# Edge products split in two around the conversions, features of the third layer on ScalarE, and the fourth layer's own part ahead of the sums

**Trace summary.** One profiled execution on the slowest core, in us unless ns is written; L12 is line 12 of the kernel. 1 busy time (PEld: TensorE's weight loads), 2 busy tenths in 40 slices (PEclk: granted clock), 3 DMA queues, 4 the chain that ended last, 5 costly groups with the idle time before them and its releaser, 6 DMA issues.

```text
span 993.4 us, 19079 instructions
## 1 busy us (share of the span) xinstructions
PE 941.2 (95%) x7105; PEld 689.5 (69%) x7105; DVE 770.4 (78%) x1164; ACT 516.5 (52%) x882; POOL 92.8 (9%) x180
## 2 busy tenths in 40 slices
PE   8889999999999999999999998999979979999995
PEld 8457788888888888888887444555668855555552
DVE  7688899999999999999997786566457774666664
ACT  6476799888888889888887611111110001111110
POOL 4100010101001001010021000000004330000000
PEclk9889999999999999999999998999989999999998
DMA  4905175474666647547333235555555535666642
GB/s 173 125 11 75 10 104 81 46 100 74 57 85 86 65 66 100 82 43 108 42 55 144 111 126 206 197 188 186 188 177 203 206 104 181 211 212 211 210 151 63
DMA packets 39882, 120.79 MB, mean 122 GB/s; under 512 B 4604, under 2 KB 24597, under 8 KB 39701
## 3 DMA queue, kind: packets, MB, share of 16 engines
q1 hardware_dynamic: 27653, 97.94, 28.0%
q0 software_dynamic: 10944, 21.30, 23.4%
q10 hardware_dynamic: 1232, 0.85, 0.3%
HBM read 169.48 MB, written 14.50 MB: 185 GB/s over the span
## 4 chain that ended last, share of the span: by engine, by line
PE 44%; DVE 34%; issue 10%; ACT 7%; DVEq 1%; DMA 1%; POOL 0%; ACTq 0%; POOLq 0%
PE f_ya L1476 14%; PE f_ya L1414 12%; DVE f_wm L1660 9%; DVE f_gb L1661 7%; PE f_ya L1464 6%; DVE f_s_mat L1666 6%; ACT f_gb L1025 4%; DVE f_s_mat L1671 2%; PE f_ya L1250 2%; PE f_yb L1357 2%; PE f_yb L1385 2%; ACT f_s_mat L1035 2%; PE f_yb L1250 1%; PE f_yb L1299 1%; PE f_ya L1299 1%
## 5 line engine op out<-in xcount | busy, mean ns | idle before, releaser
L1299 PE MATMUL f_ya<-f_x_mat,f_s_mat 128*128 128x257 f16 x2028 | 334.5, 273 | 11.7 <-DVE f_s_mat L1671 6.9
L1299 PE MATMUL f_yb<-f_x_mat,f_s_mat 128*128 128x257 f16 x2028 | 333.2, 273 | 0.0
L1299 PEld LDWEIGHTS f_ya<-f_x_mat,f_s_mat 128*128 128x128 f16 x2028 | 193.3, 98 | 41.7 <-issue 17.5
L1299 PEld LDWEIGHTS f_yb<-f_x_mat,f_s_mat 128*128 128x128 f16 x2028 | 198.2, 98 | 24.9
L1025 ACT ACTIVATE f_gb<-f_e_tile,f_expc 128x256 f32<-128x256 f32 x338 | 139.7, 493 | 0.0
L1828 DVE SCALAR_TENSOR_TENSOR f_gb<-f_gb 128x1664 f32<-128x1664 f32 x52 | 97.5, 1886 | 26.5 <-DMA f_gb<-adj_dram 26.5
L1660 DVE TENSOR_TENSOR f_wm<-f_gb,f_a 128x1792 f32<-128x1792 f32 (+1 forms) x52 | 98.2, 1888 | 16.3 <-ACT f_gb L1025 14.5
L1035 ACT ACTIVATE f_s_mat<-f_wm 128x1792 f16<-128x1792 f32 (+1 forms) x52 | 82.7, 1590 | 49.4 <-DVE f_wm L1660 49.2
L1666 DVE SCALAR_TENSOR_TENSOR f_s_mat<-f_wm,f_s_mat 128x1792 f16<-128x1792 f32 (+1 forms) x52 | 98.4, 1892 | 6.0 <-ACT f_s_mat L1035 2.2
L1671 DVE SCALAR_TENSOR_TENSOR f_s_mat<-f_gb,f_s_mat 128x1792 f16<-128x1792 f32 (+1 forms) x52 | 98.0, 1885 | 0.2 <-issue 0.2
L1661 DVE SCALAR_TENSOR_TENSOR f_gb<-f_gb,f_a 128x1792 f32<-128x1792 f32 (+1 forms) x52 | 98.1, 1887 | 0.0
(11 more groups left out here) (184 smaller groups left out, 929.8 us busy)
## 6 DMA issues: line engine op xcount, KB each, us to landing
f_gb<-adj_dram SPq DMA_DIRECT2D x52, 832.0 KB, 5.5
f_a<-f_a_dram SPq DMA_DIRECT2D x23, 832.0 KB, 4.6
f_wm<-f_a_dram SPq DMA_DIRECT2D x16, 832.0 KB, 4.5
f_rows<-adj_dram POOLq DMA_DIRECT2D x24, 416.0 KB, 7.2
f_a<-adj_t_dram POOLq DMA_DIRECT2D x26, 224.0 KB, 9.9
f_a_dram<-f_a SPq DMA_DIRECT2D x26, 224.0 KB, 3.6
f_a<-adj_t_dram POOLq DMA_DIRECT2D x26, 192.0 KB, 8.3
f_a_dram<-f_a SPq DMA_DIRECT2D x26, 192.0 KB, 4.6
```

The source lines that it names most:

```text
L1299: return pe.matmul(bank[:, 0:F + 1], s_mat[:, j, side, i], x_mat[:, j, x_side, 0:F + 1], start=start, stop=stop)
```

**Old kernel.**

| what | value |
|---|---|
| median time of three runs | 993.16 us |
| profiled execution, its own time | 995.02 us |
| span of its trace | 993.4 us |
| TensorE busy | 941.2 us (95%) |
| VectorE busy | 770.4 us (78%) |
| ScalarE busy | 516.5 us (52%) |
| GpSimd busy | 92.8 us (9%) |
| 200 to 300 us: TensorE, VectorE, ScalarE busy | 97.20, 92.74, 89.35 us, clock 1.00 |
| 720 to 740 us: the same | 14.91, 10.77, 2.96 us, clock 0.95 |
| 740 to 780 us: the same | 38.55, 31.43, 0.00 us, clock 0.94 |
| 780 to 840 us: the same | 54.93, 39.87, 2.83 us, clock 0.97 |
| 960 to 994 us: the same | 22.77, 15.65, 3.44 us, clock 0.85 |

**Task.**

```python
def layer0(h):                       # attention, positive and negative
    e = leaky_relu(Wh1 + Wh2.T, 0.2) # Wh1, Wh2: columns from h @ W @ a
    p = softmax(where(adj > 0, e, -1e12), axis=1)
    n = -softmax(where(adj > 0, -e, -1e12), axis=1)
    return elu(concatenate([p @ h, n @ h], axis=1) @ wtrans)

def layer1(h):                       # normalized by the row sums' inverse roots
    return relu((d[:, None] * adj * d[None, :]) @ h @ W1 + b1)

def layer2(h):                       # signs of weights, step of features
    return relu(adj @ (maximum(sign(h), 0) @ sign(W2).T))

def layer3(h):
    s = h @ W3
    return (1 - t) * s + t * (adj @ s)

for layer in (layer0, layer1, layer2, layer3):
    x = x + layer(maximum(layernorm(x), 0))
```

**Patch.** Four places change.

- In the first layer ScalarE makes the first four products of the next chunk ahead of the two conversions of this one, and the others behind them. The half rows, one behind each chunk before, are now two behind the first chunk, one behind the second and one behind the third. VectorE takes the residual step of both tiles of a pair together, operation by operation, and at the end of the layer it puts low parts of the second layer's features between the small steps of the norm.
- In the third layer ScalarE makes the ReLU and the high part of the fourth layer's features that VectorE made (L1888, L1891); GpSimd makes the negative mean for it.
- The matrix checks: the second layer keeps 19 of its 25, two or four a group and none in the last two; the third layer takes ten, one behind each of the pairs 1 to 10, where it took four in two places. `CHECKS1` is 25.
- In the fourth layer the part of the sum that doesn't need TensorE's result, (1 - t) times the tile's own features, is made ahead of the wait for it, one step by ScalarE and one by VectorE; behind the wait stand two steps of VectorE, where one of ScalarE and three of VectorE stood.

```diff
@@ -574,2 +574,3 @@
         gv = sb("gv", [P, 2])
+        down = sb("down", [P, 2])
         gm = sb("gm", [P, 1])
@@ -725,4 +726,5 @@
         WEIGH_AT = (3, 4, 6, 8)
-        CHECK_AT = [range(4 * g + 1, 4 * g + 5) for g in range(GROUPS - 2)] + [range(0), range(4 * GROUPS - 7, CHECKS1)]
-        CHECK_LOADS = [range(4 * g + 2, 4 * g + 6) for g in range(GROUPS - 2)] + [range(4 * GROUPS - 6, 4 * GROUPS - 5), range(4 * GROUPS - 5, CHECKS1)]
+        CHECK_AT = (range(1, 3), range(3, 7), range(7, 11), range(11, 15), range(15, 19), range(0), range(0))
+        CHECK_LOADS = (range(2, 4), range(4, 8), range(8, 12), range(12, 16), range(16, 19), range(19, 20), range(0))
+        CHECKS2 = 19
         TURN_AT = {False: (7, 10, 13, 16), True: (12, 16, 20, 23)}
@@ -730,2 +732,4 @@
         LATE_AT = ({12: (0, 0), 20: (0, 1), 25: (1, 0)}, {3: (1, 1), 13: (2, 0), 20: (2, 1)})
+        EARLY = 4
+        ROWS_AT = ((0, 1), (2,), (3,), ())
         Z_AHEAD = (15, 19, 23, 26)
@@ -861,4 +865,2 @@
 
-                load_check(12, 1, CHECKS1)
-                load_check(13, 0, CHECKS1 + 1)
                 for q in range(1, PAIRS):
@@ -874,5 +876,5 @@
                         load_slot(q - PAIRS + 4)
-                    if q == 8:
-                        load_check(13, 1, CHECKS1 + 2)
-                        load_check(14, 0, CHECKS1 + 3)
+                    n = CHECKS2 + q
+                    if n < CHECKS1 + 4:
+                        load_check(n // 2, n % 2, n)
 
@@ -954,2 +956,3 @@
                         g.tensor_scalar(gv[:, p:p + 1], mv[:, p, 1:2], EPS, None, ALU.add).then_inc(gs, 1)
+                        g.tensor_scalar(down[:, p:p + 1], mv[:, p, 0:1], -1.0, None, ALU.mult).then_inc(rstdd, 1)
                         g.wait_ge(gs, 2 * t + 1)
@@ -1014,3 +1017,3 @@
 
-                def products(m, r, k, c):
+                def products(m, r, k, c, part=None):
 
@@ -1018,10 +1021,13 @@
                     n = NC * m + c
-                    if c == 0 and not (isinstance(m, int) and m == 0):
-                        a.wait_ge(e_here[r], 16 * (k + r))
-                    if not isinstance(n, int) or n >= 2:
-                        a.wait_ge(lo_done, 2 * n - 2)
-                    settle()
-                    for j in range(lo, hi):
+                    if part != 1:
+                        if c == 0 and not (isinstance(m, int) and m == 0):
+                            a.wait_ge(e_here[r], 16 * (k + r))
+                        if not isinstance(n, int) or n >= 2:
+                            a.wait_ge(lo_done, 2 * n - 2)
+                        settle()
+                    first, last = {None: (lo, hi), 0: (lo, lo + EARLY), 1: (lo + EARLY, hi)}[part]
+                    for j in range(first, last):
                         made = a.activation(blocks(gb, c)[:, j - lo, :], e_tile[:, r, :], ACT.Copy, scale=expc[:, 0, j:j + 1])
-                    made.then_inc(g_done, 1)
+                    if part != 0:
+                        made.then_inc(g_done, 1)
 
@@ -1102,2 +1108,6 @@
                     for c in range(NC):
+                        ahead = c < NC - 1 or not known or m < PAIRS - 1
+                        after = (m, r, k, c + 1) if c < NC - 1 else (m + 1, 1 - r, k + r, 0)
+                        if ahead:
+                            products(*after, 0)
                         if c == NC - 1:
@@ -1109,7 +1119,6 @@
                                 elu_exp(2 * m - 4 + p, p)
-                        if c < NC - 1:
-                            products(m, r, k, c + 1)
-                        elif not known or m < PAIRS - 1:
-                            products(m + 1, 1 - r, k + r, 0)
-                        add_row(m, r, c)
+                        if ahead:
+                            products(*after, 1)
+                        for n in ROWS_AT[c]:
+                            add_row(m, r, n)
                 all_pairs(a, pair)
@@ -1169,6 +1178,16 @@
 
+                for t in range(TILES):
+                    p = t % 2
+                    a.wait_ge(rstdd, 2 * t + 2)
+                    if t >= 2:
+                        a.wait_ge(x_ready[3], t - 1)
+                    a.activation(ubuf[:, p, :], xs[:, t, :], ACT.Relu, bias=down[:, p:p + 1]).then_inc(nrm, 1)
+                    a.wait_ge(nrm, 2 * t + 1)
+                    a.activation(x_layer[3][:, t, 0:F], ubuf[:, p, :], ACT.Copy, scale=cst[:, p:p + 1]).then_inc(nrm, 1)
+
                 def product(t, p, s):
-                    a.wait_ge(mm_done[3], t + 1)
-                    a.activation(tb[:, p * F:(p + 1) * F], quarter[2 * s + p][:, F:2 * F], ACT.Copy,
-                                 scale=t_scaled[:]).then_inc(tl_done[3], 1)
+                    if not (isinstance(t, int) and t < 2):
+                        a.wait_ge(z_done[3], t - 1)
+                    a.activation(tb[:, p * F:(p + 1) * F], x_layer[3][:, bass.ds(t, 1), F:2 * F].rearrange("p a f -> p (a f)"),
+                                 ACT.Copy, scale=omt_scaled[:]).then_inc(tl_done[3], 1)
 
@@ -1543,3 +1562,3 @@
 
-                def variances(step, lo, hi, scaled=False):
+                def variances(step, lo, hi, scaled=False, between=()):
 
@@ -1548,4 +1567,8 @@
                     step(v.scalar_tensor_tensor(far, far, 0.25, far, ALU.mult, ALU.mult))
+                    for j in between[:1]:
+                        low1(j, j + 1)
                     step(v.tensor_tensor(var, stats[:, lo:hi, 2], stats[:, lo:hi, 5], ALU.add))
                     step(v.scalar_tensor_tensor(var, var, 1.0 / F, far, ALU.mult, ALU.add))
+                    for j in between[1:]:
+                        low1(j, j + 1)
                     if scaled:
@@ -1701,13 +1724,18 @@
 
-                def elu(t, p):
+                def elu(m):
 
-                    xt = xs[:, bass.ds(t, 1), :].rearrange("p a f -> p (a f)")
-                    v.wait_ge(ex_done, t + 1)
+                    def rows_of(t):
+                        return xs[:, bass.ds(t, 1), :].rearrange("p a f -> p (a f)")
+                    v.wait_ge(ex_done, 2 * m + 2)
                     settle()
-                    v.scalar_tensor_tensor(w_res[:], z0[:, p, :], 0.0, xt, ALU.max, ALU.add).then_inc(xc, 1)
-                    v.wait_ge(xc, 2 * t + 1)
-                    v.scalar_tensor_tensor(xt, ex[:, p, :], -1.0, w_res[:], ALU.add, ALU.add).then_inc(x_done, 1)
-                    v.wait_ge(x_done, t + 1)
-                    settle()
-                    v.bn_stats(stats[:, bass.ds(t, 1), :], xs[:, bass.ds(t, 1), :]).then_inc(xc, 1)
+                    for p in range(2):
+                        v.scalar_tensor_tensor(z0[:, p, :], z0[:, p, :], 0.0, rows_of(2 * m + p), ALU.max, ALU.add).then_inc(xc, 1)
+                    for p in range(2):
+                        v.wait_ge(xc, 4 * m + 1 + p)
+                        settle()
+                        v.scalar_tensor_tensor(rows_of(2 * m + p), ex[:, p, :], -1.0, z0[:, p, :], ALU.add, ALU.add).then_inc(x_done, 1)
+                    for p in range(2):
+                        v.wait_ge(x_done, 2 * m + 1 + p)
+                        settle()
+                        v.bn_stats(stats[:, bass.ds(2 * m + p, 1), :], xs[:, bass.ds(2 * m + p, 1), :]).then_inc(xc, 1)
 
@@ -1715,3 +1743,3 @@
 
-                def row_sizes(run):
+                def row_sizes(run, between=()):
 
@@ -1724,3 +1752,5 @@
                     ln_step(v.tensor_scalar(has_one[:, lo:hi], rowsum[:, lo:hi], 0.0, 1.0 / SCALE, ALU.is_gt, ALU.mult))
-                    variances(ln_step, lo, hi)
+                    for j in between[:1]:
+                        low1(j, j + 1)
+                    variances(ln_step, lo, hi, between=between[1:])
 
@@ -1774,4 +1804,3 @@
                             if c == 1:
-                                for p in range(2):
-                                    elu(2 * m - 4 + p, p)
+                                elu(m - 2)
                         if known and m == PAIRS - 1 and c == 1:
@@ -1786,4 +1815,3 @@
                 low1(0, 4)
-                for p in range(2):
-                    elu(t + p, p)
+                elu(PAIRS - 2)
                 row_sizes(1)
@@ -1795,8 +1823,8 @@
                 low1(8, 12)
-                for p in range(2):
-                    elu(t + 2 + p, p)
-                row_sizes(2)
-                low1(12, 16)
+                elu(PAIRS - 1)
+                low1(12, 13)
+                row_sizes(2, (13, 14, 15))
+                low1(16, 18)
                 row_scales(2)
-                low1(16, TILES)
+                low1(18, TILES)
                 v.wait_ge(late_w, 64)
@@ -1832,3 +1860,2 @@
                     def product(t, p, s):
-                        v.wait_ge(mm_done[layer], t + 1)
                         y, z, tl = quarter[2 * s + p][:, 0:F], y_sb[:, p, 0:F], tb[:, p * F:(p + 1) * F]
@@ -1837,8 +1864,9 @@
                             hi = x_layer[3][:, bass.ds(t, 1), 0:F].rearrange("p a f -> p (a f)")
```

(30 more changed lines are left out.)

**Effect.** Run time went down by 2.9%.

| | before | after |
|---|---|---|
| median time | 993.08 us (4 runs) | 965.06 us (4 runs, 962.1 to 965.67) |
| ratio | | 0.9711, 95% interval 0.9684 to 0.9739 |
| profiled execution, its own time | 995.02 us | 965.67 us |
| span of its trace | 993.4 us | 964.0 us |
| TensorE busy | 941.2 us | 933.9 us |

What follows compares the result with a forecast made beforehand. TensorE, busy for 95% of the span, was taken to bound the kernel, with VectorE pacing it in the first layer. Gains of 6 + 1 + 6.5 + 3.6 + 3 + 1.1 = 21 us gave 972 us, 964 to 983 us in 8 of 10 cases.

Steps and rivals of the forecast that it cites:

- TensorE's idle time and its time at a low clock are all that can be won: Whole kernel: TensorE is busy for 95% of the span, so only its idle and lower-clock time can be won.
- The split gives 6 us in the first layer: First layer: ScalarE makes four products during VectorE's minimum, both waits shrink, TensorE reaches 97.5% to 99% busy; 6 us.
- Two half rows behind the first chunk delay a conversion: First layer: two half rows behind the first chunk delay one conversion a pair, so 6 us is counted, not all.
- The merged residual step and the interleaved norm give 1 us: First layer: merged residual steps and the norm interleaved at its end give another 1 us.
- The checks: No checks at the second layer's end frees the third's start, 6.5 us; spreading them helps its end, 3.6 us.
- The start of the third layer gives 6.5 us: Third layer's start: TensorE's 6.5 us stop, with VectorE held by checks whose data come late, goes.
- the slow clock behind this stop and the next: Lower granted clock after the stops at the third layer's start and end vanishes; an estimated 3 us.
- The end of the third layer gives 3.6 us: Third layer's end: spread checks and two norm steps on ScalarE remove TensorE's wait for features; 3.6 us.
- The end gives 1.1 us: Kernel's very end: one ScalarE step and one VectorE step leave the chain behind the last sum; 1.1 us.
- The way to the other side: Early products before high conversions hold VectorE up 0.8 us in each of 48 chunks: about 1017 us; slower, chance 0.05.

**Why the prediction was right in sum, and where its steps missed.**

The main cause of the gain, 993.08 to 965.06 us, is that VectorE no longer holds TensorE up in three places. In the first layer it came late with low parts of the edge weights, because it waited for products and took the residual step in dependent pieces: 13.3 us. In the second layer it sat in checks of the matrix whose data had not landed: 6.6 us, the slower clock behind the stop included. At the start of the third it did so again: 6.6 us, and 1.6 us of slower clock behind them. Another 3.6 us came from the second layer's first features, which VectorE now has ready in time. The forecast was 972 us, and 964 to 983 us was to hold it.

**TensorE's idle time and its time at a low clock are all that can be won.** Right. Between the traces its idle time fell from 52.2 to 30.1 us (span less busy time), and its busy time from 941.2 to 933.9 us with the same 7105 matmuls.

**The split gives 6 us in the first layer.** The mechanism was right, the size was not: this is the largest term that was mis-sized. The forecast left TensorE 97.5% to 99% busy in this stage; after the change it is busy all the time from 120 us to the stage's end. The change took 13.3 us off the stage; with the products in one piece and the half rows apart again and all else changed, 11.0 us of them came back (978.04 us), and with the split and the new places of the half rows alone 8.9 us were gained (985.09 us). The trace before told of 6.9 and 2.9 us of waits in the steady part, 9.8 us in 20 stops. The rest is in how they are read: matmuls that last 0.27 us start every 0.11 us, so a stop costs 0.16 us more than its idle time, 3.3 us in 20 stops and 13.1 us with the waits. The other kernels with stops left agree to within 0.3 us: 20 stops and 7.8 us of waits cost 11.0 us, 8 stops and 3.2 us cost 4.4 and 4.6 us.

**Two half rows behind the first chunk delay a conversion.** They do, VectorE waits 8.5 us for conversions in twelve waits, where it waited 2.2 us, but in the whole change this cost TensorE nothing: it is busy without a gap from 120 to 540 us.

**The merged residual step and the interleaved norm give 1 us.** Too small. With the residual steps apart again the first layer was 4.6 us longer and the time 970.9 us. Taking both tiles operation by operation shortens the six steps from 2.92 to 2.01 us, once a pair, on the engine that set the pace. With the products whole it is worth only 2.3 us (540.1 us before, 537.8 us with all of the change but the split). VectorE then waits 20.8 us for products where it waited 14.5 us, so it spends what it wins on waiting: either of the two makes the other worth more. The interleaved norm is worth 1.4 us of the second layer in one trace and nothing that the timed runs show.

**The checks.** The forecast counted them from the third layer on and left the second out; this is the step that failed by omission, and 10.3 us came from that layer. Four checks in the first group held VectorE while its group's low sums were due: TensorE stood still for 4.03 us, then ran at a granted clock of 0.50 from 599 to 604 us, the lower of its two levels (1.2 GHz). Matched matmul by matmul with the kernel after, the stop cost 4.2 us and the slow clock behind it 2.4 us, and the new places of the checks alone gave just these 6.6 us. The other 3.6 us lie at the layer's start: a wait of 2.3 us for features cost 2.5 us and the slow clock behind it 1.6 us, and 0.5 us came back later. With the checks moved alone all of that stayed, and the wait stayed with the split alone as well. With the whole change but for one part of the first layer's, a part of the wait came back, and the second layer was longer by 2.0 us (products whole), 1.5 us (residual steps apart) or 1.4 us (norm in one piece). So it takes all three, and they don't divide the 3.6 us into shares.

The Trainium skill, "TensorE: Matmul & The Clock Gate", section "What's actually happening", says that the clock is held at half rate unless the engine is active; the trace agrees, with 0.50 from 599 to 604 us at the end of a stop of 4 us and behind it.

**The start of the third layer gives 6.5 us.** Right: from the layer's first matmul to that of its fifth tile 20.0 us became 13.4 us. The slower clock behind it went too (0.88 from 740 to 760 us before): sixteen matmuls had started every 0.21 us in place of 0.11 us, which is 1.6 us. The forecast had put the slow clock behind this stop and the next at 3 us.

**The end of the third layer gives 3.6 us.** Wrong: TensorE still waits 3.2 us for the fourth layer's features, and the clock behind it is still low (0.83 from 782 to 792 us). The forecast took spread checks for free. A pair costs TensorE 52 matmuls of 0.109 us, 5.7 us, and VectorE, with a check in every pair, 6.32 us. So VectorE falls behind through the layer and ends it with a backlog, as before; from the fifth tile's first matmul to the layer's last the eleven pairs take 67.1 us in place of 64.0 us. Without stops and at the full clock they would take an estimated 62.4 us (572 matmuls of 0.109 us), so they lose 4.7 us now, where they lost 1.6 us to the slow clock. Three of the stops, 2.2 us of waits, the profile puts down to loads of the matrix; with the two steps of the norm back on VectorE these fell to one of 0.9 us, but the round grew to 6.57 us, the layer by 2.5 us, and the time was 967.87 us. So VectorE's round sets the pace. Of the 6.32 us 1.18 us is a wait for the features' high part on its way over GpSimd and ScalarE. Without it the round would be an estimated 5.1 us, shorter than TensorE's, so the handover is as much to blame as the check; no run took it out.

**The end gives 1.1 us.** Right: TensorE's last wait fell from 2.21 to 1.23 us, 1.0 us.

**The way to the other side**, four early products that hold up each conversion, did not come about: VectorE's waits for products fell from 14.5 to 1.4 us, against the 6.3 us more for conversions. ScalarE makes the early ones while VectorE takes the minimum, which is the longer of the two (1.7 us against 1.8 or 2.0 us).

Between the traces the first layer gave 13.3 us for 7 us forecast, the second 10.3 us for nothing, the third 4.5 us for 13.1 us (with the clock), and the end 1.4 us for 1.1 us. So 16.6 us too little in two layers met 8.6 us too much in the third. That the median lies in the range, 1.1 us from its lower end, is in part luck.

**What to carry to other kernels.**

When engine after engine waits on the next in a ring, list the stops of the one that should set the pace and price each at its idle time plus the overlap that a pipelined stream loses (here 0.16 us), then look for all the small dependent steps on the engine that causes them, not the largest wait alone. Work that waits for a DMA, such as a check, is to be kept off an engine's queue ahead of anything that the pacing engine needs, in every stage and not only where the longest stop stands. Before such work is spread, compare the round that results with the pacing engine's: 6.3 us against 5.7 us made a new loss of 4.7 us. Count in that round the waits for handovers to other engines, not the work alone.

**What the runs showed of the hardware.**

- A TensorE stop cost more than the profile's idle time. The waits in the profile and 0.16 us for each stop explain the length of the first layer in five kernels to within 0.3 us (waits 9.8, 9.9, 7.8, 3.2 and 3.2 us in 20, 20, 20, 8 and 8 stops; 13.3, 13.5, 11.0, 4.4 and 4.6 us more than the kernel without any).
- TensorE's slow clock (0.50) cost 1.6 us behind a stop of 2.3 us, 2.4 us behind one of 4.0 us and 1.6 us behind one of 6.5 us, by the starts of the same matmuls in the traces before and after.
- Two small VectorE steps of 0.42 us that don't need each other started 0.34 us apart. A sum that needs the one right ahead of it started 0.45 us after that one's start, and statistics that need the sum ahead of them 0.68 us after it. With the other tile's step put between them six steps took 2.01 us in place of 2.92 us.
- Check and matrix loads side by side moved 267 and 279 GB/s in two rounds of the third layer (726 to 739 us), and some of TensorE's loads came late: 2.2 us of waits after, 5.0 us with the checks moved alone, where the kernel before has none. That the checks' loads are the reason is not shown.
